# A new order of every queue up to the end of the first attention block, with six PSUM banks and shared jobs

## The edit

The calls ahead of the loop and the loop's pass for p == 0 give way to a table, `STARTUP`, which lists the jobs of each engine up to the end of block 0. The list lets scores of block 0 begin after KT0, KT1 and QT0 to QT3, with KT2 and KT3 between them. XN, XTE, KVE, QE and the weight sums may stand in the list of more than one engine, with a semaphore for each of them; GpSimd takes some norms. Until the first score the projections go round six banks, the two of PA and the four of PS. The x tiles go round eight buffers for 28 tiles and not for 16, and each load waits for its own buffer's tile. The sixteen conversions of w2 (WT 1) move to the first sixteen steps of block 1, one each.

```diff
-def by_act(m, r):
-
-    return r % 4 != 3 if m else r % 2 == 1 and r < 10
+SHARED = ("XN", "XTE", "KVE", "QE", "WA")
+
+STARTUP = {
+    "pe": """
+        XT0.0 XT0.1 XT0.2 XT0.3 KV0 KV1 KV2 Q0.0 KV3 Q0.1 XT1.0 Q1.0 XT1.1 Q1.1 XT1.2 XT1.3 KV4 Q2.0 KV5 Q2.1
+        KV6 Q3.0 XT2.0 KV7 XT2.1 Q3.1 XT2.2 QT0 XT2.3 KT0 QT1 KV8 QT2 KV9 KT1 KV10 XT3.0 KV11 XT3.1 QT3 XT3.2
+        XT3.3 S S S PV S PV S PV KV12 S KV13 S KV14 KT2 S PV PV KV15 S PV S PV XT4.0 PV XT4.1 S PV XT4.2 S PV
+        PV XT4.3 KT3 PV KV16 S KV17 S PV S KV18 S PV KV19 S PV S PV S PV XT5.0 S PV XT5.1 S PV S PV S PV S PV
...
+    "act": """
+        BNA0 RX0 XN0 XN3 XN1 XTE0.0 XTE0.1 XTE0.3 KVE0 WOC0 KVE2 RX1 QE0.0 XN6 KVE3 WOC1 WOC2 XTE1.1 RQ0
+        QE1.1 RK0 WA1.0 KVE4 WA1.1 RQ1 KVE5 RX2 QE2.1 XN10 KVE6 QE3.0 WOC3 XTE2.1 QE3.1 RQ2 XTE2.3 WA1.6 RQ3
+        WA1.3 RK1 RX3 KVE8 XN15 KVE9 WA1.4 KVE10 KVE11 XTE3.1 XTE3.2 EXP EXP EXP RK2 EXP EXP KVE12 EXP RX4
+        EXP XN18 KVE14 EXP XN17 KVE15 EXP XTE4.0 EXP RK3 EXP XTE4.2 EXP WA1.12 KVE16 EXP KVE17 EXP RX5 EXP
...
+    "dve": """
+        BN0 BND0 WKC0 BN1 WKC1 BN2 WQM0 BN3 BNE0 WQM1 NM0 BN4 XN2 WQM2 BN5 XTE0.2 WQM3 BN6 KVE1 BN7 KRD0 KRD1
...
+    "sp": """
+        LK0 CONST0 SG0 LK1 SG1 LK2 SG2 LK3 SG3 LK4 SG4 LK5 SG5 LK6 SG6 LK7 SG7 LK8 SG8 LK9 SG10 LK10 SG11
+        LK11 SPL1 LK12 SG9 LK13 SG16 LK14 SG13 LK15 SPL2 LK16 SG14 LK17 SG17 LK18 SG12 LK19 SG15 LK20 SG19
...
+        SPL4 LK29 SG31 LK30 SG34 LK31 SG35 SG32 SG30 SG33 SPL5 SG40 SG39 SG37 SG38 SG41 SG36 WOS0 LXT1 SPL6
+        SG48 SG49 SG50 SG51 SG52 SG53 SG54 WQS0 SG55 SG56 SG57 SPL7 WRO0 SH1 SH7 SH0 SH3 SH2
+    """,
+}
...
-        self.banks = STEADY_BANKS
+        self.banks = PROLOGUE_BANKS
+        self.first = {}
...
+    def startup(engine):
+
+        counted = {"S": 0, "EXP": 0, "PV": 0}
+        for token in STARTUP[engine].split():
...
+            if kind == "S" and ix == [0]:
+                pl.banks = STEADY_BANKS
+                pl.first = dict(pl.held)
+            put(engine, kind, *ix)
...
+    def refill(r):
+
+        put("dve", "WT", 1, r)
+        later = [k for k in range(r + 1, 16) if SH_SLOT[k] == SH_SLOT[r]]
+        if later:
+            put("sp", "SH", later[0])
...
-    for p in range(NB + 1):
+    for engine in pl.order:
+        startup(engine)
+    stream = 0
+
+    for p in range(1, NB + 1):
...
-            while stream < min(74, pace(64 * p + k)):
-                weights(stream)
+            if stream < 16:
+                refill(stream)
                 stream += 1
...
-    XK = [X2[:, k] for k in range(4)] + [W1f.bitcast(F32)[:, 1024 * k:1024 * k + 1024] for k in range(4)]
+    XK8 = [X2[:, k] for k in range(4)] + [W1f.bitcast(F32)[:, 1024 * k:1024 * k + 1024] for k in range(4)]
+    XK = [XK8[T % (8 if T < 28 else 4)] for T in range(NT)]
...
-                if T >= 16:
-                    sp.wait_ge("XN", T // 4 * 4 - 1 if T >= 20 else 11)
-                elif T >= 8:
-                    sp.wait_ge("XN", T // 4 * 4 - 5)
-                q.dma_start(out=XK[T % (8 if T < 16 else 4)], in_=x_in[128 * T:128 * T + 128]).then_inc(sems[f"LK{T % 8}"], 16)
+                if T >= 8:
+                    sp.wait_ge("XN", T - (8 if T < 28 else 4))
+                q.dma_start(out=XK[T], in_=x_in[128 * T:128 * T + 128]).then_inc(sems[f"LK{T % 8}"], 16)
```

More of the change, by code:

```diff
@@ L40 @@
 PE_JOBS = ("XT", "KV", "KT", "Q", "QT", "WO", "F1", "F2", "WS")
-def by_act(m, r):
-    return r % 4 != 3 if m else r % 2 == 1 and r < 10
+SHARED = ("XN", "XTE", "KVE", "QE", "WA")
[5 more added lines that the diff above has]
+        PV XT4.3 KT3 PV KV16 S KV17 S PV S KV18 S PV KV19 S PV S PV S PV XT5.0 S PV XT5.1 S PV S PV S PV S PV
+        S PV XT5.2 XT5.3 S PV S PV S PV S PV KV20 S PV S PV KV21 S PV S PV KV22 S PV S KV23 S XT6.0 S PV
+        XT6.1 PV PV S PV S PV S PV XT6.2 S PV XT6.3 S PV KT4 WS1 S PV S PV S PV S PV KV24 S PV KV25 S PV KV26
+        S PV S PV KV27 S PV KT5 S PV XT7.0 XT7.1 S PV S PV S PV S PV XT7.2 KT6 S PV XT7.3 S PV S PV KV28 S PV
+        S PV KV29 S PV S PV KV30 S PV S PV KV31 S PV S PV S PV S PV S PV WS0 S PV S PV S PV KT7 S PV S PV
+        Q4.0 S PV S PV Q4.1 S PV S PV Q5.0 S PV S PV Q5.1 S PV S S PV PV S PV S PV Q6.0 S PV S PV Q6.1 S PV
+        QT4 S PV S PV S PV Q7.0 S PV S PV S PV S PV S PV Q7.1 S PV S QT5 PV S PV S PV S PV S PV QT6 S PV S PV
+        S PV QT7 S PV S PV S PV S PV S PV S PV S PV S PV S PV S PV S PV S PV S PV S PV S PV S PV S PV S PV S
+        PV S PV S PV S PV
+    """,
[4 more added lines that the diff above has]
+        EXP XN18 KVE14 EXP XN17 KVE15 EXP XTE4.0 EXP RK3 EXP XTE4.2 EXP WA1.12 KVE16 EXP KVE17 EXP RX5 EXP
+        KVE18 EXP XN23 EXP WA1.11 EXP EXP EXP EXP EXP EXP XTE5.0 EXP XTE5.2 EXP RX6 EXP RK4 EXP XN27 EXP EXP
+        KVE20 EXP EXP KVE21 EXP EXP KVE22 EXP EXP WA0.1 EXP EXP RK5 EXP EXP EXP XTE6.2 EXP EXP EXP EXP EXP
+        WA0.8 EXP RX7 EXP EXP KVE26 EXP WA0.6 EXP WA0.4 EXP RK6 EXP EXP EXP XTE7.0 EXP EXP EXP XTE7.3 EXP EXP
+        KVE28 EXP EXP KVE29 EXP EXP KVE30 EXP EXP KVE31 EXP EXP EXP EXP RK7 EXP EXP EXP EXP EXP EXP EXP QE4.0
+        EXP QE4.1 EXP EXP QE5.0 EXP EXP RQ4 EXP QE5.1 EXP EXP EXP EXP QE6.0 EXP RQ5 EXP EXP EXP EXP EXP RQ6
+        QE7.0 EXP EXP EXP EXP EXP QE7.1 EXP EXP EXP EXP RQ7 EXP EXP EXP EXP EXP EXP EXP EXP EXP EXP EXP EXP
+        EXP EXP EXP EXP EXP EXP EXP EXP EXP EXP EXP EXP EXP EXP EXP
+    """,
+    "dve": """
+        BN0 BND0 WKC0 BN1 WKC1 BN2 WQM0 BN3 BNE0 WQM1 NM0 BN4 XN2 WQM2 BN5 XTE0.2 WQM3 BN6 KVE1 BN7 KRD0 KRD1
+        NM1 XN7 XN5 KRD2 BN8 QE0.1 XTE1.0 KRD3 QE1.0 QRD0 BN9 XTE1.2 XTE1.3 QN0 BN10 QRD1 KRD4 QE2.0 BN11 QN1
+        NM2 KRD5 XN8 XN11 BN12 XTE2.0 QRD2 KVE7 BN13 XTE2.2 QN2 QRD3 BN14 KRD6 QTE0 KRD7 KTE0 QN3 BN15 QTE1
+        NM3 XN13 XN12 QTE2 BN16 KRD8 KTE1 XTE3.0 KRD9 BN17 QTE3 XTE3.3 KRD10 WA1.7 KRD11 BN18 WA1.2 BN19
+        KRD12 KVE13 NM4 WA1.5 KRD13 KTE2 KRD14 BN20 WA1.9 KRD15 BN21 XTE4.1 BN22 XTE4.3 KTE3 WA1.13 BN23
+        KRD16 WA1.10 BN24 NM5 KRD17 XN22 XN21 NRM0 BN25 KVE19 WA1.8 BN26 KRD18 KRD19 XTE5.1 BN27 XTE5.3 WA0.2
+        NM6 XN24 XN26 WA1.15 WA0.0 KRD20 WA0.3 KRD21 WA1.14 NRM1 KVE23 KRD22 BN28 KRD23 XTE6.1 XTE6.0 BN29
+        XTE6.3 WA0.5 BN30 KTE4 WSE1 BN31 KVE24 KVE25 WA0.9 NM7 KRD24 NRM2 XN29 XN28 KVE27 KRD25 KTE5 KRD26
+        KRD27 WA0.7 XTE7.1 XTE7.2 WA0.14 KTE6 WA0.13 WA0.11 KRD28 WA0.12 KRD29 WA0.15 NRM3 WA0.10 KRD30 KRD31
+        WSE0 WT0.0 KTE7 WT0.1 WT0.2 WT0.3 WT0.4 WT0.5 QRD4 WT0.6 NRM4 WT0.7 QN4 WT0.8 QRD5 WT0.9 QE6.1 WT0.10
+        QN5 QRD6 WT0.11 QN6 WT0.12 QTE4 NRM5 WT0.13 QRD7 QTE5 WT0.14 QN7 QTE6 WT0.15 QTE7 NRM6
+    """,
+    "pool": """
+        ONES0 WQC0 WQC1 WQC2 WQC3 KSQ0 KSQ1 KSQ2 XN4 KSQ3 QSQ0 QSQ1 KN0 KN1 KN2 KN3 KSQ4 KSQ5 XN9 QSQ2 KSQ6
+        KSQ7 QSQ3 KN4 KN5 KN6 KN7 XN14 KSQ8 KSQ9 KSQ10 KSQ11 KN8 KN9 KN10 KN11 KSQ12 KSQ13 XN19 KSQ14 XN16
+        KSQ15 KN12 KN13 KN14 KN15 KSQ16 KSQ17 KSQ18 XN20 KSQ19 XN25 KN16 KN17 KN18 KN19 KSQ20 KSQ21 KSQ22
+        KSQ23 KN20 KN21 KN22 KN23 KSQ24 KSQ25 XN30 XN31 KSQ26 KSQ27 KN24 KN25 KN26 KN27 KSQ28 KSQ29 KSQ30
+        KSQ31 KN28 KN29 KN30 KN31 QSQ4 QSQ5 QSQ6 QSQ7
+    """,
+    "sp": """
+        LK0 CONST0 SG0 LK1 SG1 LK2 SG2 LK3 SG3 LK4 SG4 LK5 SG5 LK6 SG6 LK7 SG7 LK8 SG8 LK9 SG10 LK10 SG11
+        LK11 SPL1 LK12 SG9 LK13 SG16 LK14 SG13 LK15 SPL2 LK16 SG14 LK17 SG17 LK18 SG12 LK19 SG15 LK20 SG19
+        LK21 SG22 LK22 SG23 LK23 SG20 LK24 SG21 LK25 SG18 LK26 SPL3 LK27 SG28 SG25 SG26 SG29 SG24 SG27 LK28
+        SPL4 LK29 SG31 LK30 SG34 LK31 SG35 SG32 SG30 SG33 SPL5 SG40 SG39 SG37 SG38 SG41 SG36 WOS0 LXT1 SPL6
+        SG48 SG49 SG50 SG51 SG52 SG53 SG54 WQS0 SG55 SG56 SG57 SPL7 WRO0 SH1 SH7 SH0 SH3 SH2
+    """,
+}
@@ L69, in put @@
         name = kind + (str(ix[-1] % SLOTS[kind]) if kind in SLOTS else
-                       str(SH_SLOT[ix[-1]]) if kind == "SH" else "")
+                       str(SH_SLOT[ix[-1]]) if kind == "SH" else "_" + engine if kind in SHARED else "")
         self.count[name] = self.count.get(name, 0) + 1
@@ L105, in make_plan @@
     put, at = pl.put, pl.at
[L108 to L118, removed]
     def tick():
@@ L122, in tick @@
         pl.flush()
[L124 to L154, removed]
     def gap(cost):
         return (cost, list)
[L159 to L166, removed]
     def q(T, h, k=None):
@@ L279, in weights @@
[L279 to L299, removed]
+    def startup(engine):
+        counted = {"S": 0, "EXP": 0, "PV": 0}
+        for token in STARTUP[engine].split():
+            kind = token.rstrip("0123456789.")
+            if kind in counted:
+                ix = [counted[kind]]
+                counted[kind] += 1
+            else:
+                ix = [int(k) for k in token[len(kind):].split(".")]
+            if kind == "S" and ix == [0]:
+                pl.banks = STEADY_BANKS
+                pl.first = dict(pl.held)
+            put(engine, kind, *ix)
+            if kind in ("KV", "Q"):
+                pl.order[engine].append((kind + "+", *ix))
@@ L300, in weights @@
```

(115 more changed lines are left out.)

72 lines of the change are left out of this document (9 added, 63 removed).

## What the kernel has to compute

```python
# per sequence of 2048 tokens, 1024 wide; 16 heads of 64, 4 key/value groups; hidden width 4096
def attn(x):                                    # x comes layer-normed once already
    xn = layernorm(x, 1e-6) * ln_scale + ln_bias
    q = xn @ Wq;  k, v = split(xn @ Wkv)        # 16 query heads, 4 key/value heads
    q, k = layernorm(q), layernorm(k)           # over the 64 of a head, scale and bias
    return softmax(q k^T / 8) v  @ Wout
def ffn(x):
    quant_w = clip(round(w / mean|w|), -1, 1) * mean|w|           # ternary
    quant_a = clip(round(x * 127 / max|x|), -128, 127) * max|x| / 127
    return quant_a(gelu(quant_a(x) @ quant_w1.T)) @ quant_w2.T
x = x + attn(layernorm(x))
x = x + ffn(layernorm(x))
```

## Baseline

| | us |
|---|---|
| time, median of three runs | 2067.97 |
| profiled execution | 2071.44 |
| its span, slowest core | 2069.9 |
| spans of the eight cores | 2058.9 to 2069.9 |
| TensorE busy | 1838.1 (89%) |
| ScalarE busy | 1422.4 (69%) |
| VectorE busy | 1115.4 (54%) |
| first exponential starts | 156.9 |
| store of attention block 0 starts | 373.1 |

### Profiler output for the unedited kernel

One profiled execution on the slowest core, in us unless ns is written; L12 is line 12 of the kernel. 1 busy time (PEld: TensorE's weight loads), 2 busy tenths in 40 slices (PEclk: granted clock), 3 DMA queues, 4 the chain that ended last, 5 costly groups with the idle time before them and its releaser, 6 DMA issues.

```text
span 2069.9 us, 42570 instructions; the slowest of 8 cores (2058.9 to 2069.9 us)
## 1 busy us (share of the span) xinstructions
PE 1838.1 (89%) x16089; PEld 866.2 (42%) x16196; DVE 1115.4 (54%) x1725; ACT 1422.4 (69%) x1495; POOL 126.9 (6%) x109
## 2 busy tenths in 40 slices
PE   3645688588999999999999999999999999999999
PEld 2212344244444444444444444444444444444444
DVE  6446776474435654565446445555456545444572
ACT  6447788477687777777777777777767777776231
POOL 0420112010000100010001000000001000000000
PEclk9777899699999999999999999999999999999999
DMA  9499776653233232412243323432333223212332
GB/s 292 141 296 335 261 247 196 194 179 77 42 77 108 83 59 70 99 66 57 47 96 90 98 47 72 113 93 47 77 108 85 59 67 62 52 47 67 86 69 70
DMA packets 236455, 229.49 MB, mean 111 GB/s; under 512 B 204384, under 2 KB 204640, under 8 KB 228192
## 3 DMA queue, kind: packets, MB, share of 16 engines
q1 hardware_dynamic: 236256, 226.76, 40.1%
HBM read 139.70 MB, written 36.70 MB: 85 GB/s over the span
## 4 chain that ended last, share of the span: by engine, by line
PE 64%; ACT 11%; DVE 9%; issue 9%; DMA 4%; POOL 1%; SPq 0%; DVEq 0%; ACTq 0%; POOLq 0%
PE PA L940 16%; PE PA L954 12%; PE PS L833 10%; PE PV L849 9%; ACT P L997 5%; PE PA L905 5%; PE PA L927 4%; DMA X<-x 2%; PE PS L954 2%; ACT H L1005 2%; ACT L983 2%; PE PS L940 2%; PE PA L875 2%; DVE s_tmp L1334 1%; DMA H<-w1t 1%
## 5 line engine op out<-in xcount | busy, mean ns | idle before, releaser
L997 ACT ACTIVATE P<-PS,s_nbnd 128x1024 bf16<-128x1024 f32 x1024 | 1078.6, 1113 | 370.4 <-PE PS L833 369.0
L940 PE MATMUL PA<-W,YB 128*128 128x512 fp8e4 x1808 | 460.9, 382 | 0.2 <-DVE H L1322 0.2
L954 PE MATMUL PA<-W,HT 128*128 128x512 fp8e4 x1792 | 436.6, 380 | 0.0
L833 PE MATMUL PS<-QB,K 64*128 64x512 bf16 x2048 | 338.9, 392 | 80.5 <-ACT P L997 77.2
L849 PEld LDWEIGHTS PV<-V,P 128*128 128x128 bf16 x8192 | 322.0, 99 | 145.6 <-issue 42.5
L849 PE MATMUL PV<-V,P 128*128 128x65 bf16 x8192 | 342.0, 196 | 17.3 <-DVE AO L1163 16.8
L1322 DVE TENSOR_SCALAR H<-PA,s_c 128x512 f32<-128x512 f32 x216 | 161.6, 750 | 301.7 <-PE PA L940 301.6
L954 PEld LDWEIGHTS PA<-W,HT 128*128 128x128 bf16 x1792 | 153.6, 98 | 198.4 <-issue 54.7
L940 PEld LDWEIGHTS PA<-W,YB 128*128 128x128 bf16 x1808 | 147.9, 98 | 200.8 <-issue 80.3
L833 PEld LDWEIGHTS PS<-QB,K 64*128 64x128 bf16 x2048 | 72.2, 94 | 305.9 <-issue 300.9
L1136 POOL TENSOR_TENSOR XQ<-XS 128x1024 f32<-128x1024 f32 x32 | 69.3, 2166 | 1206.0 <-DVE XS L1253 1206.0
(11 more groups left out here) (135 smaller groups left out, 1264.6 us busy)
## 6 DMA issues: line engine op xcount, KB each, us to landing
X<-x SPq DMA_DIRECT2D x56, 512.0 KB, 5.4
W<-w1t SPq DMA_DIRECT2D x18, 1024.0 KB, 12.8
W<-w2t SPq DMA_DIRECT2D x16, 1024.0 KB, 16.1
y<-X SPq DMA_DIRECT2D x32, 512.0 KB, 2.8
WR<-scr_wo SPq DMA_DIRECT2D x7, 2048.0 KB, 8.5
WR<-scr_wq SPq DMA_DIRECT2D x6, 2048.0 KB, 10.9
H<-w1t SPq DMA_DIRECT2D x8, 1024.0 KB, 16.4
scr_ao<-AO SPq DMA_DIRECT2D x8, 1024.0 KB, 7.1
```

Of the source, the lines that this page charges most:

```text
L833: ins = q.matmul(out=PS[:, i % 2, 512 * r:512 * r + 512], lhsT=K[64 * r:64 * r + 64, s, pr, 128 * kt:128 * kt + 128], rhs=QBc[p % 2][64 * ...
L940: ins = q.matmul(out=o, lhsT=YT[:, c], rhs=W1[:, c, 512 * n:512 * n + 512], start=(c == 0), stop=(c == 7))
L954: ins = q.matmul(out=o, lhsT=HTc[T >= DIRECT and T % 2][:, c], rhs=W2[:, c, 512 * h:512 * h + 512], start=(c == 0), stop=(c == 31))
L997: q.activation(out=P[:, i % 4], in_=PS[:, i % 2], func=AF.Exp, bias=nbnd[:, 0:1], scale=0.125).then_inc(sems["EXP"], 1)
```

## Expected

The prediction took fixed orders, not one engine, to bound the kernel up to the first attention block's end. Start 100 and block 212 us end at 312 instead of 373: 2068 - 61 + 2 = 2009 us, range 1986 to 2038.

## On the chip

The kernel now needs 2.5% less time.

The change made the kernel faster: the ratio to the kernel before is 0.9745, 95% interval 0.9707 to 0.9783. Undisturbed executions took 2015.76 and 2018.68 us, against 2067.57 and 2067.97 before; the medians of four, 2088.97 after and 2144.21 before, also hold executions in which one die or both ran at a lower clock, and the comparison leaves these out.

A forecast was written before the change was run, and what follows sets the result against it.

The forecast's parts named there:

- its last term: In the block after block 0, sixteen weight conversions that now crowd it were to cost 2 us.
- fixed orders, and no single engine: Up to the end of the first attention block, 373 us, fixed orders and no single engine were said to bound.
- The start: Up to the first exponential: 26 MB issued ahead take 86 us at 301 GB/s; 100 us taken against 157.
- The block: Block 0: 143 us of exponentials and about 49 of other ScalarE jobs, 192 at least; with 20 of stalls, 212.
- The hole in the loads: Between 60 and 90 us the DMA stands almost still at 0.09; the change was said to fill this.
- the transfers allow it: Up to the end of block 0, some 89 of 94.6 MB take 296 us at 301 GB/s, within the forecast 312.
- The rest: All after block 0 was to keep its length, but for 2 us left for sixteen weight conversions.
- The sharing: Up to the end of block 0, copies, norms and weight sums go to whichever engine has room; no size given.
- The strongest way to slower: Late transfer halts in-order queues; block 0 starts at 135 us, conversions cost 10 more: about 2082 us; slower by over 2%: 0.04.

## Review

### Why the prediction was right in its course and wrong in its reasons and its last term

**The main cause.** The kernel became faster because the stretch up to the end of the first attention block became 65.3 us shorter, of which 12.2 were lost again behind it. In that stretch ScalarE was the busiest engine, and the change takes work and waits from it: its work fell from 248.5 to 230.8 us and its idle time from 124.5 to 77.2. With the shared jobs put back on their old engines, and all else kept, ScalarE had 247.7 us of work, the store of block 0 came at 335.0 us instead of 307.8, and the kernel took 0.9869 of the time before instead of 0.9745. The sharing of jobs between engines is the largest part, 27 us; the start after two of four key blocks is worth 11, six banks 3, and with all three undone 17 us of the 65 were left, from the order of jobs and loads, with the x buffers. The prediction held that fixed orders, and no single engine, bound the stretch; the order by itself gave only those 17 us. The parts lean on each other: undone together they cost 48 us, singly 42.

**The start, forecast at 100 us instead of 157.** It came at 102.6. The number was right; the reason was not shown. It was worked out from 26 MB of transfers at 301 GB/s. The chain of work that ended with the first exponential does hold two loads, of 7.9 and 18.9 us, a quarter of its 103 us; but with the jobs back on their old engines, and the same list of loads, the start moved by 20 us to 122.2, where ScalarE had 17.5 us more work ahead of it. The estimate of ScalarE's jobs ahead of the start, 52 us, was close to the 52.8 us measured.

**The block, forecast at 212 us: 192 of ScalarE's work and 20 of stalls.** It took 205: ScalarE was busy for 178.0 and idle for 27.0. The closeness of 212 is in part luck, as work came out 14 us under the forecast and idle time 7 over it. The work was added up from lengths of single instructions, and on ScalarE one begins before the one ahead of it has ended: the rows of its instruction groups in the block add up to 188.6 us where it was busy for 178.0 and, in the kernel before, its first two exponentials took 2.10 us together, where two lengths are 2.24. ScalarE's work is a floor of the block and not its whole length: with the jobs back on their old engines it was the same in the block, 177.4 us, and the block took 213. The exponentials' wait for scores fell from 37.8 to 6.0 us, so that the jobs mixed into the block no longer stop them. The end was forecast at 312 us and came at 307.8.

**The hole in the loads, named as what the change fills.** It was filled (the DMA share between 60 and 90 us went from 0.09 to 0.87), but that is not the gain by itself. In the kernel before, with the query weights prepared first, the share in the same window rose to 0.81, and the kernel became 0.2% slower: the queue then stood 45.3 us behind ScalarE's copies of the output weights. With the change, ten 1 MB loads left out took 2.2 us off the stretch and nothing clear off the time (2015.24 and 2015.93 us against 2015.76 and 2018.68), though the DMA had been busy for 0.96 of the block. That "the transfers allow it" held; the loads as the cause were not borne out, though their order is part of what gives the 17 us.

**An earlier start as such.** With ten weight sums, and ten loads with them, moved behind the start, the kernel before began block 0 13.6 us sooner and ended it 8.7 us later. What waits in an engine's list ahead of a job does hold it: in the kernel before, TensorE's first scores and ScalarE's exponential (start, length, engine, line) stood like this:

```profile
153.61 1.04 PE L833 MATMUL PS<-QB,K 64*128 64x512 bf16 x4 [1.07 <-DVE QB L1276]
```

```profile
155.03 1.91 ACT L1092 ACTIVATE W<-W 128x2048 f32<-128x2048 f32 x1 [1.26 <-DMA W<-w2t]
156.85 0.19 ACT L1092 ACTIVATION_READ_ACCUMULATOR W<-W 128x1 f32 x1
156.94 2.10 ACT L997 ACTIVATE P<-PS,s_nbnd 128x1024 bf16<-128x1024 f32 x2
```

The scores were there at 154.65, and a sum whose piece of w2 had come at 155.03 went first. The Trainium skill, "TensorE: Matmul & The Clock Gate", section "Architectural detail: the array is 16× 32×32, not 1× 128×128", says that ScalarE and VectorE take their queues strictly in order; by that rule, the trace agrees, with these 2.3 us. But the work that was moved had to be done in the block, where ScalarE's work grew from 165.8 to 181.3 us and the exponentials' wait for scores from 37.8 to 43.7, so that what was won ahead of the block was lost in it. In the new order an earlier start did pay: with the scores held back until all four key blocks were done, the start came 24.3 us later and the store 11.5.

**The rest, forecast as unchanged but for 2 us of conversions.** This is the step that failed: it became 12.2 us longer. The prediction put 2 us on sixteen conversions of w2 that crowd the next block, and nothing on the loads between them. They come one per step where it had been one every second step, and ten of the sixteen pieces go through two buffers, where a load waits for the conversion ahead of it and the next conversion for the load. Loads of 12.1, 6.5 and 6.2 us stand one behind the other on the chain that ended last, and VectorE stood still for such loads for 11.3 us; in the kernel before, with the same reloads at half the pace, it waited for none. Without the reloads, and with all conversions in place, the rest fell back to 1698.0 us, against 1696.8 before, and the kernel took 0.9691 of the time before. With 12 instead of 2 in the sum, and the store at 307.8 instead of 312, the forecast of 2009 us becomes 2015 us; the two executions took 2015.76 and 2018.68.

**The sharing, named without a price.** The prediction said that jobs go to whichever engine has room, and put no number on it; it was in the sum only unnamed, as ScalarE's jobs were counted from the new list. It was the largest part, and what it takes from ScalarE could have been read from the lists: ScalarE gives away six norms of 1.23 us, six weight sums of 1.91, eight pairs of key and value copies of 0.39 each and one pair of transpose copies of 0.78 each, and takes on twelve query copies of 0.60. That is 26.6 us less and 7.2 more, 19.4 in all by lengths; the trace shows 17.7.

**The strongest way to slower** was that a late transfer would halt the engines' lists one after another. No wait of ScalarE's in the block is longer than 2.7 us. Something like it happened in the next block instead, with the reloads of w2, where VectorE's list stood behind them, and cost most of 12 us.

What stays open: which jobs' order gives the 17 us that are left with sharing, banks and early start undone; how much the loads ahead of the first exponential set its start; and which of the shared jobs matter, as they were only put back all together. The x buffers were not tried alone.

### What to carry to other kernels

Where all engines work from lists in order, add up the work of each engine over the stretch before you ask for transfers or buffers: the busiest engine sets a floor, and jobs that another engine can do are worth most there. Take its busy time and not the sum of single lengths, which count overlaps twice (188.6 against 178.0 us here). A DMA that is busy for 0.96 of a stretch is no proof that loads bind; leave some out and look. When jobs are moved out of a stretch, price them in the place where they land together with the loads that they wait for, buffer by buffer.

### What the runs showed of the hardware

The same norm of 128x1024 took 1.23 us on ScalarE, 0.80 to 2.70 on VectorE (about 0.80 in eight of thirteen), and 1.20 to 2.11 on GpSimd, so the price of a shared job depends on more than the engine. GpSimd's five norms that began with one of VectorE's, or up to 0.4 us after it, took 1.72 to 2.11 us, and its four others 1.20; that norms side by side on these two engines stretch one another is thus likely, but was not tried. (Minimum, median and maximum in ns, first and last start, of the three engines after the change.)

```profile
L929 ACT ACTIVATE HQ<-X,s_nmx,s_rx x7: 1223/1230/1243, 32.2 to 154.7; 128x1024 bf16<-128x1024 f32 x7
...
L1119 DVE TENSOR_SCALAR HQ<-X,s_mvx,s_rx x7: 797/1090/2704, 33.6 to 194.6; 128x1024 bf16<-128x1024 f32 x7
L1119 DVE TENSOR_SCALAR HQ<-W,s_mvx,s_rx x6: 798/802/1531, 51.9 to 135.9; 128x1024 bf16<-128x1024 f32 x6
...
L1035 POOL TENSOR_SCALAR HQ<-X,s_rx,s_nmx x6: 1198/1198/2113, 71.4 to 192.9; 128x1024 bf16<-128x1024 f32 x6
L1035 POOL TENSOR_SCALAR HQ<-W,s_rx,s_nmx x3: 1718/2101/2114, 52.2 to 135.2; 128x1024 bf16<-128x1024 f32 x3
```

TensorE's granted clock between 60 and 90 us was 1.00 after the change, with the engine busy for 21.95 of 30 us, and 0.67 before, with 16.75 us. The prediction's sum left that out. TensorE's busy time over the whole stretch went from 222.2 to 218.7 us; what the clock gave was not tried by itself.
